# A new order of the opening events, later value products, and the keys' wave term added by VectorE from a table

## What was changed

`START` is reordered: the keys' product comes before the turned keys' product, the query work moves, the conversion of the value weights and the exponential's table load move, two of four value steps leave `START`, and four small warming products ahead of `rk` are dropped. The cosine and sine tables get a semaphore each, and each user waits for the one that it reads. The values of groups 1 to 3 start 8 turns later. The wave term of all 2048 columns is made once (`fe`, four products, copied to SBUF by ScalarE); for pairs 1 to 7 VectorE adds it to the key bank, and the 28 wave products are gone. To make room, `wd` takes the place of `swapped` late in the program.

```diff
 START = [
...
+    ("lv", 0), ("wh", 0), ("wl", 0), ("ln", 0), ("xt", 0), ("lv", 1), ("f3", 0), ("xl", 0), ("ln", 1), ("kk", 0, 0), ("lv", 2),
+    ("rk", 0, 0), ("wf",), ("xt", 1), ("qp", 0), ("xl", 1), ("fe", 0), ("ln", 2), ("lv", 3), ("kf", 0, 0), ("qs", 0), ("kk", 0, 1),
+    ("rk", 0, 1), ("qh", 0), ("f3", 1), ("xt", 2), *mx_events(0, 0, 0), ("xl", 2), ("kn", 0, 0), ("ln", 3), *mx_events(0, 0, 1),
+    ("rk", 0, 2), ("kk", 0, 2), ("f3", 2), ("kf", 0, 1), ("vw",), ("xt", 3), *mx_events(0, 1, 0), ("kf", 0, 2), ("xl", 3), ("kn", 0, 1),
+    ("wh", 1), *mx_events(0, 2, 0), ("ql", 0), ("rk", 0, 3), ("kk", 0, 3), ("vl",), ("f3", 3), *mx_events(0, 1, 1), ("wl", 1),
+    ("kf", 0, 3), *mx_events(0, 2, 1), ("kn", 0, 2), *mx_events(0, 3, 0), ("gx",), ("kn", 0, 3), *mx_events(0, 3, 1), ("me", 0),
+    ("kk", 1, 0), ("v", 0, 1), ("qp", 1), ("mq", 0), ("v", 0, 0),
 ]
-WARM = {("xt", 0): 32, ("rk", 0, 0): 4}
+WARM = {("xt", 0): 32}
+FENC_AT = (0, 0, 1, 2)
-FIRST_VALUES_AT = (0, 0, 0, 0, 0, 1, 3, 5)
+FIRST_VALUES_AT = (0, 0, 0, 1, 1, 3, 3, 5)
+VALUES_AT = 1 - TURNS
...
-            at(full, GROUP * TURNS * (g - 1) + 1 + s * V_BLOCKS[g] // 2 * 2 if g else FIRST_VALUES_AT[s], "v", g, s)
+            at(full, GROUP * TURNS * g + VALUES_AT + s * V_BLOCKS[g] // 2 * 2 if g else FIRST_VALUES_AT[s], "v", g, s)
...
-                load(cos[:, cols(c)], cos_in[:, cols(c)], tables_here[c])
-                load(sin[:, cols(c)], sin_in[:, cols(c)], tables_here[c])
+                load(cos[:, cols(c)], cos_in[:, cols(c)], cos_here[c])
+                load(sin[:, cols(c)], sin_in[:, cols(c)], sin_here[c])
...
                     # TensorE, ("fe", c)
-                    last = mm(to[:, 0:OWN], wf[0:FROWS, :], four[0:FROWS, 0:OWN])
+                    last = mm(to[:, :], wf[0:FROWS, :], four[0:FROWS, CHUNK * c:CHUNK * (c + 1)])
...
-                elif kind == "kf":
+                elif kind == "kf" and ev[1] == 0:
...
                     # VectorE, ("kk", p, c)
                     dve.tensor_tensor(k, k, cos[:, at], ALU.mult).then_inc(k_roped, 1)
+                    if p:
+                        if p == 1:
+                            wait_read(dve, ("fe", c))
+                        dve.wait_ge(k_roped, n + 1)
+                        dve.tensor_tensor(k, k, fenc[:, at], ALU.add).then_inc(k_fenced, 1)
```

More of the change, by code:

```diff
@@ L142, in make_plan @@
             at(rows, b + (TURNS + 2 if last else PROJ_AT), "pj", p, h)
+    for c in range(CHUNKS):
+        at(full, FENC_AT[c], "fe", c)
     for p in range(1, PAIRS):
@@ L154, in make_plan @@
         at(cols, TURNS * p + MAX_TURNED_AT, "me", p)
+        at(full, TURNS * p + MAX_TURNED_AT, "mq", p)
     for g in range(PAIRS // GROUP):
         for s in range(BLOCKS // V_BLOCKS[g]):
-            at(full, GROUP * TURNS * (g - 1) + 1 + s * V_BLOCKS[g] // 2 * 2 if g else FIRST_VALUES_AT[s], "v", g, s)
-    for p in range(1, PAIRS):
-        at(full, TURNS * p + MAX_TURNED_AT, "mq", p)
+            at(full, GROUP * TURNS * g + VALUES_AT + s * V_BLOCKS[g] // 2 * 2 if g else FIRST_VALUES_AT[s], "v", g, s)
     for ev, t in EXPERT_AT.items():
@@ L228, in block_kernel @@
         k_sins, k_turns = [sb(f"k_sin{s}", [P, CHUNK]) for s in range(2)], [sb(f"k_turn{s}", [P, CHUNK]) for s in range(2)]
-        q_turn, q_sum, fenc = (sb(n, [P, OWN]) for n in ("q_turn", "q_sum", "fenc"))
+        q_turn, q_sum = (sb(n, [P, OWN]) for n in ("q_turn", "q_sum"))
+        fenc = sb("fenc", [P, N])
         probs = sb("probs", [P, SLOTS, 2, TURN, OWN])
@@ L243, in block_kernel @@
         wg_high, wg_low = sb("wg_high", [P, HIDDEN], F32R), sb("wg_low", [P, HIDDEN], F32R)
-        wd = sb("wd", [P, 2, EXPERTS * D])
         hT = sb("hT", [P, 2, OWN])
@@ L253, in block_kernel @@
         four_raw = probs[:, 0:SLOTS // 2, :, :, :].rearrange("p s h j q -> p (s h j q)")
+        wd = swapped[:, :].rearrange("p (q n) -> p q n", q=2)
         beats = cos[:, 0:N // 2].rearrange("p (b e f) -> p b e f", e=EXPERTS, f=EXPERTS)
@@ L259, in block_kernel @@
         ring = [bank(f"ring{i}") for i in range(RING_SLOTS)]
-        x_here, tables_here, four_here = ([sem(f"{n}{c}") for c in range(CHUNKS)] for n in ("x_here", "tables_here", "four_here"))
+        x_here, cos_here, sin_here, four_here = ([sem(f"{n}{c}") for c in range(CHUNKS)] for n in ("x_here", "cos_here", "sin_here", "four_here"))
         w_here, wv_here, wf_here, swapped_here = sem("w_here"), sem("wv_here"), sem("wf_here"), sem("swapped_here")
@@ L279, in block_kernel @@
         k_sined, turn_here, k_summed, k_rest_done = sem("k_sined"), [sem(f"turn_here{s}") for s in range(2)], sem("k_summed"), sem("k_rest_done")
+        k_fenced = sem("k_fenced")
         q_turned, q_summed, q_high_done, q_low_done = sem("q_turned"), sem("q_summed"), sem("q_high_done"), sem("q_low_done")
@@ L395, in _ @@
                     load(earlier[:, :, :], earlier_in, route_here)
+                elif ev == ("S", 52):
+                    sp.wait_ge(k_sined, CHUNKS * (PAIRS - 1))
                     load(wd[:, :, :], wd_in, down_here)
@@ L490, in fill @@
                 elif kind == "fe":
+                    c = ev[1]
                     pe.wait_ge(wf_done, 1)
-                    pe.wait_ge(four_done, 1)
-                    last = mm(to[:, 0:OWN], wf[0:FROWS, :], four[0:FROWS, 0:OWN])
+                    pe.wait_ge(four_done, c + 1)
+                    last = mm(to[:, :], wf[0:FROWS, :], four[0:FROWS, CHUNK * c:CHUNK * (c + 1)])
                 elif kind == "hd":
@@ L501, in fill @@
                     _, p, c = ev
-                    if c == 0:
-                        pe.wait_ge(wl_done, 1)
+                    pe.wait_ge(wl_done, 1)
                     wait_read(pe, ("xt", c))
@@ L514, in fill @@
                     _, g, s = ev
-                    if g == 0 and s == 0:
+                    if g == 0:
                         pe.wait_ge(wvl_done, 1)
-                    if g == 0 and s % 2 == 0:
                         wait_read(pe, ("xt", s // 2))
@@ L598, in _ @@
                     w, at = slice(P * K, P * (K + 1)), slice(CHUNK * c, CHUNK * (c + 1))
-                    if p and c == 0:
+                    if c == 0:
                         pe.wait_ge(wl_done, p + 1)
+                    if p == 0:
+                        wait_read(pe, ("xt", c))
                     if n >= 2:
@@ L603, in _ @@
                     three(k_banks[n % 2][:, :], wh[p % 2][:, w], wl[p % 2][:, w], xh[:, at], xl[:, at]).then_inc(k_filled, 1)
-                elif kind == "kf":
[L605 to L612, removed]
+                elif kind == "kf" and ev[1] == 0:
+                    c = ev[2]
+                    to = k_banks[c % 2][:, :]
+                    pe.wait_ge(k_roped, c + 1)
+                    mm(to, ident[:, :], k_turns[c % 2][:, :], start=False, stop=False)
+                    pe.wait_ge(four_done, c + 1)
+                    if c == 0:
                         pe.wait_ge(wf_done, 1)
@@ L696, in handle @@
                 elif kind == "fe":
-                    act.copy(fenc[:, :], to[:, 0:OWN]).then_inc(emptied["act"], 1)
+                    act.copy(fenc[:, CHUNK * ev[1]:CHUNK * (ev[1] + 1)], to[:, :]).then_inc(emptied["act"], 1)
                 elif kind == "qh":
@@ L844, in handle @@
                     at = slice(CHUNK * c, CHUNK * (c + 1))
-                    dve.wait_ge(tables_here[c], 32)
+                    dve.wait_ge(sin_here[c], 16)
                     if c >= 2:
@@ L853, in handle @@
                     dve.wait_ge(k_filled, n + 1)
+                    if p == 0:
+                        dve.wait_ge(cos_here[c], 16)
                     if p:
@@ L864, in handle @@
                     k = k_banks[n % 2][:, :]
-                    dve.wait_ge(k_waved, n + 1)
+                    dve.wait_ge(k_fenced, n + 1 - CHUNKS)
                     dve.wait_ge(turn_here[n % 2], 64 * ((n - CHUNKS) // 2 + 1))
@@ L877, in handle @@
                         dve.wait_ge(q_low_done, p)
+                    else:
+                        dve.wait_ge(cos_here[0], 16)
+                        dve.wait_ge(sin_here[0], 16)
                     dve.tensor_tensor(q_turn[:, :], to[:, OWN:2 * OWN], sin[:, 0:OWN], ALU.mult)
@@ L965, in _ @@
                     if p == 0:
-                        wait_read(pool, ("fe",))
+                        wait_read(pool, ("fe", 0))
                     wait_read(pool, ("qp", p))
@@ L969, in _ @@
                     pool.wait_ge(q_turned, p + 1)
-                    pool.tensor_tensor(q_sum[:, :], q_sum[:, :], fenc[:, :], ALU.add).then_inc(q_summed, 1)
+                    pool.tensor_tensor(q_sum[:, :], q_sum[:, :], fenc[:, 0:OWN], ALU.add).then_inc(q_summed, 1)
                 elif kind == "ql":
```

## What the kernel has to compute

```python
xn = layernorm(x)                        # 2048 x 128
q, k, v = split(xn @ w_qkv.T)            # 16 heads of 64
fenc = fourier @ w_fproj.T + b_fproj     # 2048 x 64, the same for every head
q = q * cos + rotate_half(q) * sin + fenc
k = k * cos + rotate_half(k) * sin + fenc
attn = softmax(q @ k.T / 8)
out = x + (attn @ v) @ w_out.T + b_out + moe(xn)   # 8 experts, top 2
```

## Where the time went without the edit

| | |
|---|---|
| median of 3 runs | 302.12 us (298.34 to 324.21) |
| profiled execution | 299.58 us, span 297.7 us on the slowest core |
| spans of the cores | 288.5 to 297.7 us |
| granted clock of the cores | 0.965 to 0.999 |
| busy, share of the span | TensorE 91%, VectorE 68%, GpSimd 55%, ScalarE 45% |
| chain that ended last | TensorE 73%, VectorE 11%, ScalarE 5%, issue 5%, DMA 4% |

### Its profile

One profiled execution on the slowest core, in us unless ns is written; L12 is line 12 of the kernel. 1 busy time (PEld: TensorE's weight loads), 2 busy tenths in 40 slices (PEclk: granted clock), 3 DMA queues, 4 the chain that ended last, 5 costly groups with the idle time before them and its releaser, 6 DMA issues.

```text
span 297.7 us, 6284 instructions; the slowest of 8 cores (288.5 to 297.7 us)
## 1 busy us (share of the span) xinstructions
PE 270.4 (91%) x2414; PEld 201.5 (68%) x2414; DVE 202.8 (68%) x418; ACT 132.7 (45%) x237; POOL 164.1 (55%) x103
## 2 busy tenths in 40 slices
PE   8757889789999999999999999989999998798995
PEld 8534557667767777777777777767777665565554
DVE  3645675576858895887687677767776786249482
ACT  2454644435644464355535553455355533341211
POOL 0123311466756885688568847784788567600610
PEclk9968999799999999999999999999999999788899
DMA  5996002511243121112111311131112111000000
GB/s 114 252 267 214 2 1 62 143 26 37 62 100 127 35 67 35 37 37 70 29 35 39 86 24 32 30 85 23 29 37 54 26 36 32 0 2 0 0 2 18
DMA packets 10428, 17.19 MB, mean 58 GB/s; under 512 B 2486, under 2 KB 4120, under 8 KB 10144
## 3 DMA queue, kind: packets, MB, share of 16 engines
q1 hardware_dynamic: 10400, 16.81, 22.3%
HBM read 9.33 MB, written 0.13 MB: 32 GB/s over the span
## 4 chain that ended last, share of the span: by engine, by line
PE 73%; DVE 11%; ACT 5%; issue 5%; DMA 4%; SPq 2%; DVEq 0%; ACTq 0%
PE ring L404 22%; PE oT L404 20%; PE scores_at L404 20%; PE k_bank L404 11%; DMA probs<-in_x 3%; DVE mparts L884 3%; DVE acc L928 2%; DVE k_bank L867 1%; ACT kh L690 1%; ACT probs L668 1%; SPq L336 1%; DVE cos L787 1%; DVE kl L873 1%; DMA k_turn<-k_sin 1%; SPq L383 1%
## 5 line engine op out<-in xcount | busy, mean ns | idle before, releaser
L323 POOL TENSOR_TENSOR sums<-sums,probs 128x1024 f32<-128x1024 f32 x45 | 107.1, 2381 | 57.9 <-ACT probs L630 42.5
L884 DVE TENSOR_REDUCE mparts<-ring 128x1 f32<-128x512 f32 x128 | 82.5, 686 | 48.1 <-PE ring L404 47.2
L630 ACT ACTIVATE probs<-scores_at 128x1024 f32<-128x1024 f32 x64 | 65.9, 1030 | 91.6 <-PE scores_at L404 81.7
L404 PE MATMUL oT<-probs,v 128*64 128x256 f32 x512 | 64.2, 393 | 0.0
L404 PEld LDWEIGHTS oT<-probs,v 128*64 128x64 f32 x512 | 34.5, 139 | 21.8 <-issue 7.8
L404 PE MATMUL scores_at<-qh,kh 64*128 64x256 f32 x256 | 42.7, 326 | 5.1 <-issue 4.2
L404 PEld LDWEIGHTS scores_at<-qh,kh 64*128 64x128 f32 x256 | 25.0, 187 | 19.4 <-issue 16.6
L404 PE MATMUL scores_at<-ql,kh 64*128 64x256 f32 x256 | 37.1, 281 | 0.0
L404 PE MATMUL scores_at<-qh,kl 64*128 64x256 f32 x256 | 37.0, 280 | 0.0
L404 PE MATMUL scores_at<-mq,share 64*128 64x256 f32 x256 | 36.9, 279 | 0.0
L690 ACT CAST kh<-k_bank 128x512 fp32r<-128x512 f32 x32 | 18.8, 586 | 32.9 <-DVE k_bank L867 31.0
(11 more groups left out here) (130 smaller groups left out, 423.9 us busy)
## 6 DMA issues: line engine op xcount, KB each, us to landing
k_turn<-k_sin SPq DMA_DIRECT2D x112, 64.0 KB, 2.1
w_raw<-in_w SPq DMA_DIRECT2D x6, 192.0 KB, 2.6
probs<-in_x SPq DMA_DIRECT2D x4, 256.0 KB, 7.6
cos<-in_cos SPq DMA_DIRECT2D x4, 256.0 KB, 7.4
sin<-in_sin SPq DMA_DIRECT2D x4, 256.0 KB, 9.6
swapped<-in_swapped SPq DMA_DIRECT2D x1, 1024.0 KB, 12.7
wd<-in_wd SPq DMA_DIRECT2D x1, 1024.0 KB, 5.9
probs<-in_four SPq DMA_DIRECT2D x4, 196.0 KB
```

Source lines behind the costliest of these rows:

```text
L323: eng.tensor_tensor(to, to if n > 1 else old, new, ALU.add).then_inc(summed, 1)
L404: return pe.matmul(o, l, r, start=start, stop=stop, skip_group_check=True)
L630: act.activation(probs[:, t % SLOTS, :, :, :].rearrange("p a b c -> p (a b c)"), scores_at[:, :, :].rearrange("p a b -> p (a b)"), ACT.Exp ...
L884: dve.tensor_reduce(mparts[:, OWN_BLOCKS * h + i_q, c:c + 1], to[:, :], AX.X, ALU.max).then_inc(emptied["dve"], 1)
```

## Timing with the edit

The kernel now needs 4.3% less time.

The kernel takes 287.44 us (median of 4 runs, 286.64 to 288.53), against 301.57 us before (4 runs). The ratio is 0.9568, with a 95% interval of 0.9479 to 0.9656. It is faster by about 4%, and the time lies in the forecast range of 283 to 299 us. The profiled execution took 286.64 us, and the spans of its cores are 281.2 to 284.9 us.

The account below looks back on a forecast made before the run. TensorE was taken to set the pace from about 60 to 240 us. Waves net about 5 us, the opening about 2 and later values 1: 8 us off undisturbed times near 299 us gives 291 us, range 283 to 299.

Parts of the forecast that it names:

- the opening (2 us): Before the full stretch, TensorE busy 5.48 of 10 us from 10 to 20: the new order gains about 2 us.
- the later values (1 us): Work moves from a full stretch into the one from 240 us, where TensorE has 4 us idle: 1 us gained.
- the waves (5 us): From 60 to 240 us, 28 products leave TensorE (6.4 to 11.8 us), less 0.8 and 3 us: net about 5 us.
- Much of this waits for loads whose order stays: In the opening, much of TensorE's time waits for loads kept in order, limiting the gain to about 2 us.
- 0.92 to 1.68 for four products: From 60 to 240 us, each wave product taken off TensorE was priced at 0.23 to 0.42 us.
- VectorE's 3 us: From 60 to 240 us, 28 additions (19.3 us) delay VectorE and return partly as TensorE's waits: 3 us taken off.
- the ring: Filled by TensorE and emptied in order by VectorE; its delay was to return partly as TensorE's waits, 3 us.
- The way to a slower kernel: VectorE bounds 60 to 240 us, ring empties late, 6 us added: 305 us; slower by over 2% had 0.06.
- path from a full stretch to an emptier one: Later values move work into the stretch from 240 us, only its beginning getting any: 1 us.

## Review

### Why the time was right and its parts were not

The forecast was 291 us, and 287.44 us was measured. The time fell within its range, but each of the three terms of the sum was wrong in size: the opening (2 us) and the later values (1 us) were too small, and the waves (5 us) were too large. That the errors nearly cancelled was luck.

The times of the runs mix two things: the work itself, and the granted clock of TensorE on the slowest core. The table parts them, by the mean span of those cores whose granted clock was 0.979 to 0.984 (in brackets their number). The rows between the first and the last each undo something in the kernel after.

| kernel | time, us | span at that clock, us | clock of the slowest core, mean |
|---|---|---|---|
| after | 287.44 | 285.1 (6) | 0.981 |
| old opening put back | 297.58 | 290.9 (14) | 0.966 |
| wave products put back, no additions | 289.88 | 286.0 (6) | 0.976 |
| early values put back | 294.12 | 287.7 (7) | 0.964 |
| additions left out | 289.33 | 285.5 (6) | 0.973 |
| wave products and early values put back (only the opening new) | 293.93 | 288.3 (5), from two of six executions | 0.978 |
| ScalarE's old order in the opening | 293.13 | 288.1 (12) | 0.972 |
| before | 300.94 | 294.6 (32) | 0.969 |

In one execution of the kernel after, a core at a clock of 0.975 took 286.7 us and one at 0.999 took 280.6, so 0.01 of clock goes with some 2.5 us (an estimate from these two; the falls can lie in different parts of a run). With it the two columns give the times against the first row within about 1 us, but for the row of which two executions are counted: early values cost 2.6 us at the same clock, and the 0.017 less of it on the slowest core some 4.

- **Main cause: the order of the opening, all that comes before the first exponential.** With the old opening put back alone the kernel took 297.58 us, 10.1 us more. At the same clock that is 5.8 of the 9.5 us between the kernels before and after; some 4 us of the 10.1 go with the lower clock. The first exponential moved from 40.7 to 47.8 us (on cores at full clock, from between 38.8 and 40.7 to between 44.9 and 45.3), and the pairs of heads 1 to 6 kept their lengths to a tenth. With ScalarE's old order put back in three places of the opening it took 293.13 us: at the same clock 3.0 of the 5.8 us, about half. There a 0.28 us cast of the wave weights stood behind 1.65 us of normalisations for the third chunk of x. The other half (TensorE's order, the query work, two value steps fewer, the dropped warming products) no run separates.
- **The step that failed: "Much of this waits for loads whose order stays, so the new order is worth about 2 us."** The loads did stay, and the opening still shrank by 6.6 us by the medians. The chain of the one slowest core passed through a load there, but ScalarE, which never showed as busy (5 of 10 us), held up the rest by the order of its queue. Of the load of the exponential's table in that queue, the Trainium skill, page "ScalarE: Activation LUTs", section "What ACT_TABLE_LOAD costs", gives about 1283 ns for the load and 2.66 us with a drain. The trace agrees with the first: it has 1.28 us, and the next instruction starts 0.01 us later, so the measured 1.28 decides here.
- **The waves: forecast 5 us net, measured 2.4 us in time and 0.9 at the same clock.** With the 28 products put back and the additions dropped the kernel took 289.88 us, and the intervals overlap. In the steady pairs the gain is 0.24 us per pair, where the forecast had 0.92 to 1.68 for four products. A product's place is not its price. The step of 0.33 us that left contained about 0.1 us that the next full-height product now pays behind the 64-row products; 0.68 us of longer waits and steps around the widened maximum and the products for the maximum came back per pair. The page "TensorEngine Tiling (Array Packing)" of the Trainium skill, section "Key Properties", says that a change of tiling mode drains TensorE. The trace fits that, with 0.34 us for such a first product against 0.23 for the same product behind another of full height; it shows the longer step and not the drain.
- **VectorE's 3 us: nothing.** The forecast took off 3 us for additions that delay the ring. Without the 28 additions the kernel took 289.33 us, no less than the 287.44 with them, and every pair kept its length. VectorE filled its waits: on one core its busy time in 58 us rose from 44.35 to 49.94, and its waits over the span for TensorE's products for the maximum fell from 44.5 to 29.6 us. The way to a slower kernel, VectorE becoming the bound, did not come, although it was 86% busy (25.92 of 30 us).
- **Later values: forecast 1 us, 2.6 at the same clock, 6.7 in the run.** With the values early again the kernel took 294.12 us. Most of the work's share was where the forecast did not look: pair 0 was 2.2 us longer on cores whose clock had not fallen there. Pair 4 was 1.0 longer and pair 6 0.9 shorter, so what left pair 4 came back in pair 6, and the forecast's path from a full stretch to an emptier one was worth 0.1. The other 4 us go with the clock of the slowest core, 0.964 against 0.981.
- **The parts add up at the same clock, and not in time.** In time the losses of the three undone parts sum to 19.2 us (10.1, 2.4 and 6.7), and the change gained 13.5 us against the 300.94 us that the kernel before took beside them. At the same clock they sum to 9.3 us (5.8, 0.9 and 2.6), and the change gained 9.5. The new opening without the other two parts took 293.93 us, 6.9 us less than before, 6.3 at the same clock; so the opening is worth about 6 us of work, and the rest of its effect is clock.

### What to carry to other kernels

Before pricing a new order by the busy share of an engine, read the opening of each in-order queue by itself: an engine that is half idle can set the pace when a short instruction on the chain stands behind a long one that waits. Cut the traces at the same event of every stage (here the first exponential of each pair) before believing a sum: a right total can hide wrong terms. When runs differ in granted clock, compare cores of the same clock before adding up what each part is worth. The price of a removed product is what the next instruction starts earlier by, after any wait that ends at a fixed time, and not its duration.

### What was not expected of the hardware

The granted clock differed from kernel to kernel, and not only from run to run. As a mean over the eight cores it was 0.988 to 0.993 in the four executions of the kernel after, and 0.969 to 0.979 in the ten with the old opening put back: the two do not overlap. With the values early again it was 0.982 to 0.986, with ScalarE's order put back 0.980 to 0.988, and in the kernel before 0.976 to 0.985, but for the executions over 320 us. With the new opening alone, the profiled execution had 0.993 and the five others 0.978 to 0.985, so the new opening alone does not keep the clock up. The low level is 1.2 GHz, half of the full clock. With ScalarE's order put back, pair 6 took 30.4 us on four cores and 28.9 on three: one fall of the clock in that pair costs 1.5 us. Why the clock falls more often in one kernel than in another, no run here shows.
